# Gathering typed messages: the sum of the two message parts is placed one tile earlier in VectorE's program

## The chip, the cores and the metric

The kernel runs on one core of one Trainium2 chip. The metric is the device time of one execution in microseconds (us). The kernel before takes 3808.37 us, the median of 3 runs (3803.86 to 3809.11). The profile that is read here was taken of the execution of 3803.86 us; the span from its first to its last instruction is 3802.1 us.

## The reference

Four layers of a graph network run over 6250 nodes with 128 features and 100,000 edges, each followed by a residual and a layer norm. The change is in the third layer, which sends along each edge a message that depends on the edge's type:

```python
msg_input = jnp.concatenate([x[src], x[dst]], axis=-1)
all_msgs = jnp.einsum('ec,tch->eth', msg_input, Wmsg) + bmsg
messages = jnp.take_along_axis(all_msgs, edge_type[:, None, None], axis=1)[:, 0]
agg = jax.ops.segment_sum(messages, dst, num_segments=N)
agg = agg / jnp.maximum(count, 1.0)
h = jnp.concatenate([x, agg], axis=-1) @ Wupd + bupd
```

After it come a layer norm and a GELU, and the fourth layer. The code calls the third layer's gather "layer 2", counting from 0.

## The kernel before

**Edges in blocks, tiles of 512.** The edges lie sorted in blocks of `BLK` = 4, and 128 blocks make a tile of 512 edge slots. There are `TILES` = 258 tiles, worked off in `RR` = 43 turns of `RING` = 6. For each layer the kernel first gathers (each edge fetches a row of its source node, and the rows are scattered to DRAM in the order of the targets) and then reduces (rows are read back and summed by target node). Gathering is a product on TensorE: a one-hot matrix, made on VectorE, times the node rows in SBUF.

**The typed gather.** The messages of all nodes for the three types lie in SBUF as three bf16 parts (high, middle, low) of each float. For each tile `gather_typed` (L1382) runs 4 blocks x 3 types x 2 matmuls = 24 matmuls: L1391 multiplies the one-hot with the high and middle parts side by side, L1393 adds the low part onto the middle one. A tile's result takes two PSUM banks, one of `PAIRS` = 3 pairs (`pair_bank`), with 256 columns for each block: 128 of the high part, 128 of the rest.

**Who does what for tile r.**

- VectorE, `typed_hots` (L1824): three instructions (L1831) write the one-hots of tile r for the three types into one of two slots, `hots3[:, r % 2]`. So they wait for the semaphore `gathered` of tile r-2, whose one-hots lay in that slot; they count up `src_hots`.
- TensorE, `gather_typed`: waits for `src_hots` of tile r and for `staged` of tile r-3, whose PSUM pair it takes. After its 24 matmuls it counts up `gathered`. At the start of each turn it loads six addresses into registers (`loaded(at_msg, ...)`).
- ScalarE, `send_tiles(i)` (L957): waits for `gathered` of tile r and copies the rest part from PSUM to `node_rows` in `ring_raw` (L971), counts up `lesser_in`. In turns 1 to 7 it also runs 7 activations (L1057) behind the turn's last copy.
- VectorE, `join` (L1818): waits for `lesser_in` of its tile and adds the high part from PSUM to `node_rows` (L1822), counts up `staged`.
- GpSimd, `scatter_block` (L792): waits for `staged` of the tile and issues an indirect DMA of its 512 rows to `gbuf` (L796).
- SyncE loads the lanes from which the one-hots are made, three tiles at a time, into `zr` and `zt`, as soon as `src_hots` shows that three are used up.

**What sets the order.** Each engine works off its own program in the order written; between engines only semaphores hold. On VectorE the one-hots and the sums of all tiles stand in one line. In the kernel before `join` of tile r-2 stands behind the one-hots of tile r, and the last two sums stand behind the last turn:

```python
if r > 1 or not first_of(i):
    join(i, r - 2)
```

Of the kernel before, what the change touches and what calls it, by code (L numbers as in the profile page):

```python
# [53 lines left out]
RING = 6  # L54
RR = TILES // RING
# [41 lines left out]
def fills_before(stage, r):  # L97
    def of(s):
        if s[0] == "g":
            return EVEN if s[1] < 2 else RR  # L100
        if s[1] == 2:
            return RR if r % LANE_SETS == 0 else 0
        return (EVEN, ODD, 0)[r % LANE_SETS]

    return sum(of(s) for s in FILLS[:FILLS.index(stage)])
# [36 lines left out]
def first_of(i):  # L142

    return isinstance(i, int) and i == 0


class Chain:
# [18 lines left out]
    def link(self, ins):  # L166

        self.wait(self.mark(ins))
# [11 lines left out]
def gnn_kernel(nc, x, src, dst, edge_attr, edge_type, edge_weight, u, W0, b0, W1, b1, W2, b2,  # L180
               g0, bt0, g1, bt1, g2, bt2, L1W, L1b, Wmsg, bmsg, Wupd, bupd, gam2, bet2,
               W3, b3, gam3, bet3, out):
    with ExitStack() as ctx:
# [249 lines left out]
        def pair_bank(r):  # L433
            return banks(2 * (r % PAIRS), 2 * BLK * D).rearrange("p (j n) -> p j n", j=BLK)
# [1165 lines left out]
        def _(dve):  # L1600
# [214 lines left out]
            def source_hots(layer):  # L1815
                base = GATHERED[layer]

                def join(i, r):  # L1818
                    dve.wait_ge(lesser_in, i * RING + (r + 1))
                    dve.sem_inc(issued, 1)  # L1820
                    rows = node_rows[:, r % RING, :].rearrange("p (k w) -> p k w", k=BLK)[:, :, 0:D]
                    dve.tensor_tensor(rows, rows, pair_bank(r)[:, :, 0:D], ALU.add).then_inc(staged, 1)  # L1822

                def typed_hots(i):  # L1824
                    for r in range(RING):
                        if r % LANE_SETS == 0:
                            dve.wait_ge(rows_in[r], i * 16 + (16 * fills_before(("s", 2), r) + 16))
                            dve.sem_inc(issued, 1)
                        dve.wait_ge(gathered, i * RING + (base + RING - 2 + r + 1))
                        for t in range(TYPES):  # L1830
                            ins = dve.tensor_scalar(hots3[:, r % 2, t, :],  # L1831
                                                    lane_bc[r // LANE_SETS][:, r % LANE_SETS, :], row_t[:, t:t + 1], None,
                                                    ALU.is_equal)
                        ins.then_inc(src_hots, 1)
                        if r > 1 or not first_of(i):
                            join(i, r - 2)

                def one_hots(h, odd, beside=None):
                    i = h * 2 + odd
                    for r in range(RING):  # L1840
                        if r % LANE_SETS == 0:
                            dve.wait_ge(rows_in[r + odd], h * 16 + (16 * fills_before(("s", layer), r + odd) + 16))
                            dve.sem_inc(issued, 1)
                        dve.wait_ge(gathered, i * RING + (base + r + 1))
                        dve.tensor_tensor(hots[:, r, :], (lane_odd if odd else lane_bc)[r // LANE_SETS][:, r % LANE_SETS, :],  # L1845
                                          row_shown.broadcast_to([P, BLK * P]), ALU.is_equal).then_inc(src_hots, 1)
                        if beside is not None:
                            beside(i - 2, r)

                if layer != 2:  # L1850
                    link(dve.tensor_copy(row_shown, row_t[:, 1:2]))
                if layer == 2:
                    typed_hots(0)
                    with dve.Fori(1, RR) as i:
                        typed_hots(i)
                    for r in range(RING - 2, RING):
                        join(RR - 1, r)
                elif layer == 1:
                    with dve.Fori(0, ODD) as h:
                        for odd in range(2):  # L1860
                            one_hots(h, odd)
                    one_hots(ODD, 0)
                else:
                    for odd in range(2):
                        one_hots(0, odd)
                    dve.wait_ge(st["g3"]["z"], STEPS)
                    with dve.Fori(1, 1 + STEPS // 2) as h:
                        for odd in range(2):
                            one_hots(h, odd, own_terms)
                    one_hots(1 + STEPS // 2, 0, own_terms)  # L1870
                    one_hots(1 + STEPS // 2, 1)
                    with dve.Fori(2 + STEPS // 2, ODD) as h:
                        for odd in range(2):
                            one_hots(h, odd)
                    one_hots(ODD, 0)
# [131 lines left out]

            dve.wait_ge(lanes_ready, 3)
            source_hots(1)
            reduce(1, (sums_zero, 1))  # L2010
            mark(dve.tensor_scalar(sd[:, :], sums[:, :, D], 1.0, None, ALU.max))
# [73 lines left out]
            g2_results(STEPS - 1)  # L2085
            mid_part(GROUPS - 1)
            source_hots(2)
            dve.wait_ge(gathered, RING + GATHERED[3])
            reduce(2, (sums_zero, 2))
# [57 lines left out]
            with dve.Fori(0, STEPS) as i:  # L2147
                for j in range(Z_CUT):
                    g = i * STEP + j
                    ins = dve.tensor_scalar(tile(At, g), tile(X, g), small[:, 0, bass.ds(g, 1)],  # L2150
                                            small[:, 1, bass.ds(g, 1)], ALU.mult, ALU.add)
                ins.then_inc(st["g3"]["r"], 1)
            source_hots(3)
            dve.wait_ge(gathered, RING + GATHERED[3] + TILES)
            dve.wait_ge(x_normed, 2 * GROUPS + STEPS)
# [43 lines left out]
```

## Time and profile before

| | |
|---|---|
| median of 3 runs | 3808.37 us |
| the profiled execution's own time | 3803.86 us |
| its span | 3802.1 us |
| busy share of the span | TensorE 75%, VectorE 66%, GpSimd 49%, ScalarE 40% |
| the typed gather | 2201 to 2757 us of the span |
| TensorE busy in it | 528.88 of 556 us |
| VectorE busy in it | 394.79 us |
| ScalarE and GpSimd busy in it | 171.02 and 261.04 us |
| chain that ended last, 2190 to 2765 us | L1391 61.4%, L1393 30.6%, VectorE L1831 3.3%, issue 2.0% |

The times of engines are the busy time of their own instructions. A matmul's duration reaches from its start to its end in the array, and several run at once, so that the 3096 matmuls of L1391 and the 3096 of L1393 overlap; it is the distance between their starts that tells the pace. "Idle before" is the time in which an engine stood still ahead of an instruction, and the releaser is what ended the wait. A wait for several semaphores is put down to the one that came last by the profile. Register loads and branches do not count as busy.

### The profile page before, as it was taken

The numbers are of one execution on the slowest core, as the hardware profiler recorded it, in microseconds if no ns is written. First come the engines' busy times: TensorE is split into PE (matmuls) and PEld (weight loads), VectorE is DVE, ScalarE is ACT, GpSimd is POOL, SyncE is SP. The second block draws the span as 40 slices with busy tenths as digits, with TensorE's granted clock in tenths as the row PEclk, the third lists the DMA queues.
The fourth block names the chain that finished last, engine by engine and source line by source line (L and its number), as shares of the span: only waits on it lengthen the run. The fifth ranks groups of instructions, "written<-read, shape, count | busy, mean of one in ns | idle before, by whom it ended". The sixth has DMA issues, their size and how long they took to land.

```text
span 3802.1 us, 95408 instructions
## 1 busy us (share of the span) xinstructions
PE 2856.5 (75%) x23184; PEld 2443.4 (64%) x23185; DVE 2522.0 (66%) x7127; ACT 1513.0 (40%) x4309; POOL 1877.4 (49%) x2267
## 2 busy tenths in 40 slices
PE   8555544444449986877998889999999958787996
PEld 6323322222239955776998378888888947776994
DVE  7666666666657787554677677777766777554666
ACT  0111000000014445555675433222256347887665
POOL 4777777777753333777333344444432006774000
PEclk9999999999999998998998799999999979998998
DMA  6444444444449925886885034444367817886883
GB/s 217 151 141 147 149 143 144 148 148 141 147 160 289 292 74 175 278 279 212 287 295 165 9 133 166 166 169 171 128 211 225 287 40 263 277 280 198 284 282 121
DMA packets 419028, 721.53 MB, mean 190 GB/s; under 512 B 68624, under 2 KB 198169, under 8 KB 417932
## 3 DMA queue, kind: packets, MB, share of 16 engines
q1 hardware_dynamic: 330492, 494.35, 41.7%
q0 software_dynamic: 88464, 226.43, 15.9%
q14 instruction: 53, 0.43, 0.0%
q8 instruction: 19, 0.31, 0.0%
HBM read 481.26 MB, written 285.09 MB: 202 GB/s over the span
## 4 chain that ended last, share of the span: by engine, by line
PE 41%; POOL 23%; issue 13%; DMA 11%; DVE 5%; SPq 2%; ACT 2%; DVEq 1%; POOLq 1%; ACTq 0%
POOL slots L742 19%; PE ps L1357 18%; PE ps L1391 9%; DMA gbuf<-ring_raw,to_blk 8%; PE ps L1393 5%; POOL gbuf L796 3%; DMA ring_raw<-gbuf 3%; PE ps L1232 2%; PE ps L1438 1%; PE ps L1429 1%; SPq L493 1%; PE ps L1514 1%; PE ps L1403 1%; SPq L614 1%; ACT ring_raw L968 1%
## 5 line engine op out<-in xcount | busy, mean ns | idle before, releaser
L796 POOL DMA_INDIRECT gbuf<-ring_raw,to_blk x774 | 765.0, 988 | 738.3 <-DVE ring_raw L1822 284.1
L742 POOL DMA_INDIRECT slots<-ring_raw,idx_edges x782 | 751.2, 961 | 242.2 <-issue 242.2
L1357 PE MATMUL ps<-ring_raw,memory 128*128 128x128 f32 (+2 forms) x6576 | 787.3, 279 | 83.8 <-DVE memory L1790 49.6
L1357 PEld LDWEIGHTS ps<-ring_raw,memory 128*128 128x128 f32 x6576 | 765.3, 193 | 113.3 <-issue 65.0
L1790 DVE TENSOR_TENSOR memory<-dst_lane,lane_ids 128x512 f32<-128x512 f32 x774 | 541.8, 701 | 73.1 <-POOL dst_lane L760 51.9
L1268 PE MATMUL ps<-memory 128*49 128x343 bf16 (+6 forms) x784 | 263.5, 489 | 387.8 <-DVE memory L1686 386.4
L1391 PE MATMUL ps<-memory 128*128 x3096 | 526.3, 273 | 30.3 <-DVE memory L1831 25.4
L1393 PE MATMUL ps<-memory 128*128 x3096 | 520.2, 220 | 0.0
L1800 DVE TENSOR_TENSOR memory<-memory,ps 128x128 f32 (+2 forms) x1032 | 294.7, 286 | 315.9 <-PE ps L1357 300.6
L927 ACT ACTIVATE memory<-lane_ids,dst_lane 128x128 f32<-128x128 f32 x1032 | 331.0, 395 | 400.9 <-PE ps L1357 303.8
L1268 PEld LDWEIGHTS ps<-memory 128*49 128x49 bf16 x784 | 113.9, 159 | 530.3 <-DVE memory L1686 301.5
L1391 PEld LDWEIGHTS ps<-memory 128*128 128x128 bf16 x3096 | 303.2, 98 | 76.0 <-issue 39.8
L1403 PE MATMUL ps<-memory 128*128 x2064 | 268.7, 291 | 85.9 <-ACT ring_raw L968 49.7
L879 ACT COPY ring_raw<-memory 128x49 f32 (+1 forms) x112 | 26.0, 232 | 767.1 <-DMA slots<-ring_raw,idx_edges 767.0
L1403 PE MATMUL ps<-X,memory 128*128 x2064 | 265.5, 289 | 78.3 <-DVE memory L1845 35.3
L1403 PEld LDWEIGHTS ps<-memory 128*128 128x128 f32 x2064 | 254.0, 202 | 100.6 <-issue 99.0
L1403 PEld LDWEIGHTS ps<-X,memory 128*128 128x128 f32 x2064 | 250.7, 200 | 93.3 <-issue 92.5
L971 ACT COPY ring_raw<-ps 128x512 f32<-128x512 f32 x258 | 151.6, 587 | 389.3 <-PE ps L1393 389.1
L1393 PEld LDWEIGHTS ps<-memory 128*128 128x128 bf16 x3096 | 302.2, 98 | 4.8
L968 ACT ACTIVATE ring_raw<-ps,edge_w 128x128 f32<-128x128 f32 x1032 | 279.8, 404 | 63.0 <-issue 40.7
L1845 DVE TENSOR_TENSOR memory<-memory,ps 128x512 f32<-128x512 bf16 x252 | 173.8, 690 | 116.4 <-PE ps L1403 115.7
L1697 DVE SCALAR_TENSOR_TENSOR memory<-memory,ps 128x128 bf16<-128x128 int16 x784 | 217.5, 334 | 0.0
(275 smaller groups left out, 4516.7 us busy)
## 6 DMA issues: line engine op xcount, KB each, us to landing
ring_raw<-gbuf SPq DMA_DIRECT2D x669, 268.0 KB, 3.7
ring_raw<-in_edge_attr SPq DMA_DIRECT2D x111, 448.0 KB, 3.9
ring_raw<-slots SPq DMA_DIRECT2D x153, 272.0 KB, 4.0
zr<-lane_rows SPq DMA_DIRECT2D x87, 384.0 KB
zt<-lane_rows SPq DMA_DIRECT2D x87, 384.0 KB
memory<-lane_rows SPq DMA_DIRECT2D x84, 384.0 KB
memory<-slots SPq DMA_DIRECT2D x105, 272.0 KB, 3.7
memory<-gbuf SPq DMA_DIRECT2D x105, 268.0 KB, 3.8
```

The source lines that it names most:

```text
L742: pool.indirect_dma_start(edges, bass.IndirectOffsetOnAxis(idx_edges[0:n, u, j:j + 1], 0), edge_rows[0:n, u, j, :], None).then_inc(scatter ...
L796: pool.indirect_dma_start(gbuf, bass.IndirectOffsetOnAxis(to_blk[:, t:t + 1], 0), node_rows[:, r, :], None, bounds_check=NBLK - 1, oob_is_ ...
L927: ins = act.activation(hots[:, r, j * P:(j + 1) * P], lane_ids[:, :], ACT.Abs, bias=dst_lane[:, bass.ds(at, 1)], scale=-1.0)
L968: ins = act.activation(rows[:, j, 0:D], parts[:, j, :], ACT.Copy, scale=edge_w[:, bass.ds(at * BLK + j, 1)])
L1268: ins = pe.matmul(counts_of(s)[:, j * GROUPS:].rearrange("p (n g) -> p n g", g=GROUPS), hot2[:, u, 0, :, j], hot2[:, u, 1, :, j][:, None, ...
L1357: ins = pe.matmul(bank(r % 3, width), hots[:, r, j * P:(j + 1) * P], rows[:, j, 0:width], start=j == 0, stop=j == BLK - 1)
L1391: pe.matmul(to.rearrange("p (k d) -> p k d", d=D), hot, msgs[:, 0:2, bass.ds(at[r] + t * D, D)], start=t == 0, stop=False, skip_group_chec ...
L1393: ins = pe.matmul(to[:, D:2 * D], hot, msgs[:, 2, bass.ds(at[r] + t * D, D)], start=False, stop=t == TYPES - 1, skip_group_check=True)
L1403: ins = pe.matmul(bank(r)[:, j * P:(j + 1) * P], hots[:, r, j * P:(j + 1) * P], nodes[:, bass.ds(at[r], D)], start=True, stop=True)
L1697: ins = dve.scalar_tensor_tensor(out=junk[:, j, :], in0=key_bc[:, u, j * P:(j + 1) * P], scalar=key_f[:, bass.ds(r * CB + j, 1)], in1=earl ...
L1790: dve.tensor_tensor(hots[:, r, :].rearrange("p (k d) -> p k d", d=P), lane.broadcast_to([P, BLK, P]), lane_ids[:, None, :].broadcast_to([P ...
L1800: dve.tensor_tensor(to, to, bank(r % 3, width), ALU.add).then_inc(added, 1)
```

## The change

`join` of tile r-1, not r-2, stands behind the one-hots of tile r. The first sum comes in behind the second tile's one-hots, and a single sum is left behind the last turn. No instruction is added or taken away on any engine; the number of sums, one-hots, copies, matmuls and scatters stays 258 each (774 of L1831, 6192 matmuls). The semaphores and the values that are waited for stay the same for each tile.

```diff
@@ typed_hots @@
                         ins.then_inc(src_hots, 1)
-                        if r > 1 or not first_of(i):
-                            join(i, r - 2)
+                        if r or not first_of(i):
+                            join(i, r - 1)
...
                     with dve.Fori(1, RR) as i:
                         typed_hots(i)
-                    for r in range(RING - 2, RING):
-                        join(RR - 1, r)
+                    join(RR - 1, RING - 1)
```

VectorE's program where the typed gather begins, as the difference of the two. L1831 are one-hots (three for each tile, the first of them with the wait `gathered`), L1822 is a sum, `zr` holds the lanes of three tiles:

```order
 L1831 TENSOR_SCALAR memory<-zr,row_t 128x512 [waits rows_in0,gathered]
 L1831 TENSOR_SCALAR memory<-zr,row_t 128x512 x2
 L1831 TENSOR_SCALAR memory<-zr,row_t 128x512 [waits gathered]
 L1831 TENSOR_SCALAR memory<-zr,row_t 128x512 x2
+L1822 TENSOR_TENSOR ring_raw<-ring_raw,ps 128x4x128 [waits lesser_in]
 L1831 TENSOR_SCALAR memory<-zr,row_t 128x512 [waits gathered]
 L1831 TENSOR_SCALAR memory<-zr,row_t 128x512 x2
```

The sum of tile 0 now stands between the one-hots of tile 1 and those of tile 2; before, the first sum came behind the one-hots of tile 2. From there on every sum is one tile further ahead; inside the loop the rows read the same in both programs, with the tile's number in the sum one higher.

VectorE's program where the typed gather ends. L1854 is the loop's end, L1790 the first one-hots of the reduction that follows:

```order
 L1854 REGISTER_ALU
 L1854 COMPARE_AND_BRANCH
-L1822 TENSOR_TENSOR ring_raw<-ring_raw,ps 128x4x128 [waits lesser_in] x2
+L1822 TENSOR_TENSOR ring_raw<-ring_raw,ps 128x4x128 [waits lesser_in]
 L1790 TENSOR_TENSOR memory<-dst_lane,lane_ids 128x512 [waits products,gathered]
 L1790 TENSOR_TENSOR memory<-dst_lane,lane_ids 128x512 [waits products] x4
```

One sum instead of two is left behind the loop. The programs of the other engines are unchanged.

## Rows read from the trace of the kernel before

**Rows 1.** Busy time by stretch: us from the start, engines, granted clock, DMA share.

```profile
0.00:800.00 800.00, 413.08 (x2701) 265.95 (x2703) 543.35 (x2070) 80.61 (x273) 574.29 (x587) 1.00 0.48 154
...
2201.00:2757.00 556.00, 528.88 (x6192) 478.41 (x6192) 394.79 (x1029) 171.02 (x311) 261.04 (x257) 1.00 0.45 160
```

**Rows 2.** Waits, 2201 to 2757 us: us in total, times, longest.

```profile
ACT ring_raw L971 <- PE ps L1393: 389.1, 252, 8.7
...
DVE memory L1831 <- PE ps L1393: 156.4, 252, 3.9
PEld ps L1391 <- issue: 39.8, 43, 5.7
PE ps L1391 <- DVE memory L1831: 25.4, 19, 5.4
...
DVE ring_raw L1822 <- ACT ring_raw L971: 4.6, 6, 1.3
```

**Rows 3.** Groups by line, 2190 to 2765 us: busy us, mean ns, idle before.

```profile
L1391 PE MATMUL ps<-memory 128*128 x3096 | 526.3, 273 | 30.3 <-DVE memory L1831 25.4 <-issue 3.4
...
L1822 DVE TENSOR_TENSOR ring_raw<-ring_raw,ps 128x512 f32<-128x512 f32 x258 | 177.4, 688 | 4.8 <-ACT ring_raw L971 4.6
L971 ACT COPY ring_raw<-ps 128x512 f32<-128x512 f32 x258 | 151.6, 587 | 389.3 <-PE ps L1393 389.1
L1831 DVE TENSOR_SCALAR memory<-zr,row_t 128x512 bf16<-128x512 bf16 x387 | 117.9, 362 | 102.7 <-PE ps L1393 102.7
```

**Rows 4.** Timeline of VectorE in a turn: start us, us, what, idle before.

```profile
2507.67 0.88 DVE L1831 TENSOR_SCALAR memory<-zt,row_t 128x512 bf16<-128x512 bf16 x3 [0.46 <-PE ps L1393]
2508.50 0.69 DVE L1822 TENSOR_TENSOR ring_raw<-ring_raw,ps 128x512 f32<-128x512 f32 x1
2509.65 0.88 DVE L1831 TENSOR_SCALAR memory<-zr,row_t 128x512 bf16<-128x512 bf16 x3 [0.46 <-PE ps L1393]
...
2511.63 0.88 DVE L1831 TENSOR_SCALAR memory<-zr,row_t 128x512 bf16<-128x512 bf16 x3 [0.46 <-PE ps L1393]
...
2514.12 1.00 DVE L1831 TENSOR_SCALAR memory<-zr,row_t 128x512 bf16<-128x512 bf16 x3 [0.97 <-PE ps L1393]
...
2522.04 0.88 DVE L1831 TENSOR_SCALAR memory<-zr,row_t 128x512 bf16<-128x512 bf16 x3 [0.46 <-PE ps L1393]
...
2524.02 0.88 DVE L1831 TENSOR_SCALAR memory<-zr,row_t 128x512 bf16<-128x512 bf16 x3 [0.46 <-PE ps L1393]
2524.86 0.69 DVE L1822 TENSOR_TENSOR ring_raw<-ring_raw,ps 128x512 f32<-128x512 f32 x1
2527.57 0.88 DVE L1831 TENSOR_SCALAR memory<-zr,row_t 128x512 bf16<-128x512 bf16 x3 [2.02 <-PE ps L1393]
```

**Rows 5.** Timeline of ScalarE, the same stretch.

```profile
2509.75 0.59 ACT L971 COPY ring_raw<-ps 128x512 f32<-128x512 f32 x1 [1.39 <-PE ps L1393]
...
2527.73 0.59 ACT L971 COPY ring_raw<-ps 128x512 f32<-128x512 f32 x1 [3.02 <-PE ps L1393]
```

**Rows 6.** Timeline of TensorE across the end of a turn.

```profile
2509.39 0.22 PE L1393 MATMUL ps<-memory 128*128 x1
2509.45 0.27 PE L1391 MATMUL ps<-memory 128*128 x1
...
2511.37 0.22 PE L1393 MATMUL ps<-memory 128*128 x1
2511.75 0.28 PE L1391 MATMUL ps<-memory 128*128 x1 [0.16 <-issue]
```

**Rows 7.** Timeline of TensorE at the end of the next turn.

```profile
2525.15 0.28 PE L1391 MATMUL ps<-memory 128*128 x1 [1.17 <-DVE memory L1831]
...
2525.45 0.28 PE L1391 MATMUL ps<-memory 128*128 x1
```

**Rows 8.** Timeline, all engines, an early turn in which the sum waits for the copy.

```profile
2229.22 2.80 ACT L1057 ACTIVATE X<-X,nmr,rstd  x7
...
2231.93 0.56 ACT L971 COPY ring_raw<-ps 128x512 f32<-128x512 f32 x1
...
2232.63 0.69 DVE L1822 TENSOR_TENSOR ring_raw<-ring_raw,ps 128x512 f32<-128x512 f32 x1 [0.51 <-ACT ring_raw L971]
```

**Rows 9.** Timeline, a later stage: two VectorE instructions with no wait between.

```profile
3151.25 0.68 DVE L1845 TENSOR_TENSOR memory<-zr,ps 128x512 f32<-128x512 bf16 x1
3151.85 0.34 DVE L1926 TENSOR_SCALAR X<-X,rstd,nmr  x1
```

## The prediction, made before the changed kernel ran

> **What bounds the kernel now.** I read the busy times by stretch first. In the typed gather, 2201 to 2757 us, TensorE is busy 528.88 of 556 us and VectorE 394.79 [rows 1]. Then the waits of that stretch [rows 2]: ScalarE and VectorE wait for TensorE's L1393 252 times each, and only 19 waits of TensorE are put down to VectorE. So TensorE sets the pace, and VectorE has slack. How much, the timeline shows [rows 4]: VectorE is released by one tile after another at 2507.67 and 2509.65, a pace of 1.98 us. In each it spends 0.88 on three one-hots and 0.69 on a sum, and then stands idle for 0.46. The groups [rows 3] say the same of the whole stage: sums 688 ns, copies 587 ns, one-hots 362 ns each, and only 4.8 us of waiting ahead of the sums.
>
> In that order no sum stands ahead of anything that TensorE needs soon. When tile r-2 is done, the one-hots of tile r start at once and are ready 0.88 us later; TensorE, then in tile r-1, needs them after 1.98 us. ScalarE's copy of tile r-2 runs beside the one-hots and the sum follows. TensorE's other wait, `staged` of tile r-3, is older still.
>
> Besides the tiles there are the ends of the 43 turns, where TensorE reloads its addresses. 258 x 1.98 is 511 us, the stage takes 556, so the ends cost some 45 us. They alternate: at 2511.37 the last matmul of a turn starts and at 2511.75 the next turn's first [rows 6], at the next end the first starts at 2525.15 after 1.17 us of idle time [rows 7], 1.13 us behind VectorE's release of 2524.02 [rows 4]. The profile names L1831 there, but the one-hots needed were begun at 2522.04 and done by 2522.92, so TensorE waits for its own program (the releaser `issue` in rows 2 is the same thing: 43 times, 39.8 us).
>
> **What the change does.** The sum of tile r-1 stands behind the one-hots of tile r and ahead of those of r+1. It waits for ScalarE's copy of r-1, and that for TensorE's end of r-1. So the one-hots of r+1, which need only a free slot, queue behind a wait for the tile that TensorE just ended, a copy and a sum, while TensorE has only tile r to work on. The chain from the release by r-1 (the time at which VectorE starts in the kernel before) to the start of r+1 on TensorE is:
>
> - release to start of the copy: 2509.65 to 2509.75, 0.10 us [rows 4, 5]
> - the copy: 0.59 [rows 5]
> - its end to the start of the sum: 2231.93 + 0.56 to 2232.63, 0.14 [rows 8]
> - start of the sum to start of the one-hots behind it, without a wait between: 0.60, as 3151.25 to 3151.85, where the first lasts 0.68 [rows 9]; bounds 0.60 to 0.69, the sum's whole length
> - three one-hots: 0.88 [rows 4]
> - their end to TensorE's start: no row shows this, since TensorE never waits for them here. The nearest are VectorE's reaction to TensorE, 2511.37 + 0.22 to 2511.63, 0.04 [rows 4, 6], and ScalarE to VectorE, 0.14 [rows 8]. I take 0.05, bounds 0 and 0.14.
>
> The sum is 2.36 us. In a continuous run TensorE starts tile r+1 about 0.20 us ahead of the release by r, as the first matmul at 2509.45 against VectorE's 2509.65 [rows 4, 6], which is 1.98 - 0.20 = 1.78 us behind the release by r-1. So tile r+1 starts 0.58 us late.
>
> A stop costs more than its length. From the first matmul after one to the release by the same tile it takes 2511.75 to 2514.12, 2.37 us, and 2525.15 to 2527.57, 2.42 us, against 0.20 + 1.98 = 2.18 in a continuous run [rows 4, 6, 7]: the first matmuls of L1391 lie 0.30 us apart, not 0.17. I take 2.40. Release by r-1 to release by r+1 is then 2.36 + 2.40 = 4.76 instead of 3.96: **0.80 us more for a tile that is stopped.**
>
> Not every tile is. When r+1 has been stopped, the release by r+1 comes 2.78 us behind that by r, while the one-hots of r+2, behind the sum of r, are ready 2.31 us behind it, and TensorE wants them after 2.58. So stopped and unstopped tiles take turns. In a turn of six the end of the turn gives VectorE extra time before tile 1 (the release by tile 0 comes 2.49 or 3.55 us behind that by tile 5 of the turn before [rows 4]), so tile 1 goes free, tile 2 is stopped, 3 free, 4 stopped, 5 free. For tile 2 the copy starts 0.16 behind the release, not 0.10 (2527.57 to 2527.73 [rows 4, 5]), so its stop costs 0.86. Tile 0 meets the turn's end: where TensorE would start 0.12 us behind the release (2511.63 to 2511.75), that is 2.10 behind the release by tile 4, and the one-hots come at 2.36, 0.26 late; where it would start 1.13 us behind, they are early.
>
> **The sum.** 43 turns x (0.80 + 0.86) = 71.4 us. Half the turn ends, 21 x 0.26 = 5.5. In the seven turns with activations, ScalarE is occupied for 2.80 us behind the turn's last copy [rows 8], so the copy of tile 0 starts 0.10 + 0.59 + 2.80 = 3.49 us behind the release by tile 5; that is 0.57 late where the turn's end is short (2.75 + 0.17 = 2.92), three times, 1.7 us. Together 79 us. The last sum of the stage waits for the last copy as before, so nothing is gained at the end. The profiled execution took 3803.86 us, which makes 3883; the median of the runs is 4.5 us above it, which makes 3887. Between them I predict 3886 us.
>
> What I cost at nothing: the scatters come earlier by some 2 us relative to their tile, and what waits for them, ScalarE's copy into the same slot six tiles later, waits for TensorE alone in rows 2 and 3. The lanes are loaded three tiles ahead, and tiles get longer, not shorter. The granted clock stays at 1.00, the upper level (2.4 GHz): the stretch 0 to 800 us has TensorE busy 413.08 of 800 us at 1.00 [rows 1], with more idle time than 0.6 us in 4.8.
>
> On the step from sum to one-hots, rows 9 show a VectorE instruction that starts 0.08 us before the one ahead of it ends, and the one-hots' last and the sum overlap by 0.05 (2524.02 + 0.88 against 2524.86 [rows 4]). The Trainium skill, in VectorE: DVE Perf Modes, section The DRAIN you can't avoid, says that "the next op does not start until the 8-stage pipe empties". By that rule the one-hots would start at the sum's end, 0.09 us later, 2.5 times in a turn, some 10 us more in all and a time of 3896. By the rows the overlap stands, and the sum keeps to them.
>
> **Rivals.**
>
> 1. *The stop is mostly hidden.* If the handovers cost nothing (0.69 sum, 0.59, 0.88: 2.16 us) and TensorE makes up its slow start, a stopped tile loses 2.16 - 1.78 = 0.38 us, 86 times 0.38 = 33 us: 3841. With 2.36 and no slow start it is 86 x 0.58 + 5.5 = 55: 3863. For it: matmul ends are modelled, so the 0.20 is soft. Against it: the two restarts above, both slow.
> 2. *The turns' ends don't break the pattern.* If three tiles in every turn are stopped in full, also tile 0 behind its address load (the load starting only when the stopped program gets there), it is 129 x 0.80 = 103: 3911. For it: the load is in TensorE's own program. Against it: in rows 6 half the loads are nearly hidden.
> 3. *Faster.* The 25.4 us in 19 waits of TensorE on L1831 [rows 2] could be true waits, for `staged` of tile r-3 at a turn's start, because VectorE runs late there. Then a sum one tile earlier frees them: 3808 - 25 = 3783. It decides if the sum is late when TensorE starts a turn. Against it: that sum ended two tiles earlier, and VectorE had been idle 0.46 us in each [rows 4].
> 4. *The change doesn't do what it says*, the one-hots still run first: no change, 3808. The order of VectorE's program speaks against it.
>
> **How the numbers follow.** The forecast (60 to 95 us more, which takes in the bounds 0 to 0.14 of the last handover and the rule above) has a chance of 0.72, rival 1 0.12, rival 2 with anything slower still 0.11, rival 3 0.02, rival 4 and other ways to no change 0.03. The range 3850 to 3920 leaves out the lower part of rival 1, the long end of rival 2 and rivals 3 and 4. A measurement of this kernel tells 0.2%, some 8 us, from no change: slower by more 0.95, within 0.03, faster 0.02.
>
> **What would show it.** In the new trace the sums L1822 wait for L971 (some 1 us in most tiles, 200 us or more in all), and TensorE waits for L1831 about 100 times. Releases by tiles come 1.98 and 2.8 us apart in turn. The gather takes some 635 us instead of 556, TensorE's busy time grows little, and everything before and after keeps its length. The forecast is wrong if TensorE has fewer than 80 or more than 130 such waits, if the stopped tiles lose other than 0.8 us, if the clock leaves 1.00, or if another stage moves by more than 5 us.

## The result and the profile after

| | before | changed |
|---|---|---|
| median of 3 runs | 3808.37 us (3803.86 to 3809.11) | 3914.29 us (3910.37 to 3915.84) |
| span of the profiled execution | 3802.1 us | 3915.6 us |
| the typed gather, first to last copy L971 | 550.07 us | 654.84 us |

The changed kernel is slower: the ratio to the kernel before is 1.028, 95% interval 1.0256 to 1.0303. The forecast was 3886 us in a range of 3850 to 3920. The direction, the chain behind the stops and the tiles that are stopped within a turn came as forecast. The cost of a stop and that of the turn's end were put too low, 79 us in all where 106 came; the forecast's own band of 60 to 95 us was missed, and the wider range was met 6 us below its upper end.

By stretch, the kernel after (columns as in rows 1):

```profile
0.00:2203.00 2203.00, 1457.74 (x10282) 1160.12 (x10283) 1456.18 (x4475) 674.24 (x1952) 1305.69 (x1675) 0.97 0.56 181
2203.00:2863.00 660.00, 560.20 (x6192) 480.36 (x6192) 379.80 (x1027) 170.58 (x309) 250.01 (x257) 1.00 0.40 134
2863.00:3915.00 1052.00, 877.17 (x6710) 812.64 (x6710) 672.70 (x1627) 667.31 (x2049) 310.48 (x336) 0.92 0.69 223
```

105 of the 113 us between the two spans lie in the typed gather. It begins 2 us later. The part behind its last copy takes 1053.6 us instead of 1046.7, and among the kernels below, which don't touch it, it varies from 1047 to 1055. The granted clock is 1.00 over the gather, the upper level. VectorE is busy for 15 us less than in rows 1, with nearly as many instructions in the window (1027 against 1029): it works no more, it only stands at another place.

The waits of the gather, the kernel after (as rows 2):

```profile
ACT ring_raw L971 <- PE ps L1393: 494.0, 254, 8.7
...
DVE ring_raw L1822 <- ACT ring_raw L971: 280.2, 258, 4.7
PEld ps L1391 <- issue: 132.4, 129, 5.7
PE ps L1391 <- DVE memory L1831: 87.0, 118, 5.4
```

The row to look at is VectorE's, L1822. In rows 2 the sums waited for the copy 6 times, 4.6 us; now every one of the 258 does, 280.2 us. VectorE's 156.4 us of waiting for TensorE ahead of the one-hots are gone, and in their place TensorE waits for the one-hots 118 times where it was 19. Of these, 86 are the stops of tiles 2 and 4 in the 43 turns; the other 32 stand at turns' ends, where most of them are waits for the address load, as below. VectorE's idle time has moved from a place where nobody wanted the next instruction to one ahead of the instruction that TensorE wants.

One stopped tile, the kernel after, all three engines (timeline; start, length, instruction, idle before):

```profile
2503.74 0.59 ACT L971 COPY ring_raw<-ps 128x512 f32<-128x512 f32 x1 [2.43 <-PE ps L1393]
2504.47 0.69 DVE L1822 TENSOR_TENSOR ring_raw<-ring_raw,ps 128x512 f32<-128x512 f32 x1 [1.54 <-ACT ring_raw L971]
2505.08 0.87 DVE L1831 TENSOR_SCALAR memory<-zt,row_t 128x512 bf16<-128x512 bf16 x3
2505.72 0.59 ACT L971 COPY ring_raw<-ps 128x512 f32<-128x512 f32 x1 [1.39 <-PE ps L1393]
...
2506.19 0.28 PE L1391 MATMUL ps<-memory 128*128 x1 [0.60 <-DVE memory L1831]
...
2508.67 0.59 ACT L971 COPY ring_raw<-ps 128x512 f32<-128x512 f32 x1 [2.36 <-PE ps L1393]
2510.65 0.59 ACT L971 COPY ring_raw<-ps 128x512 f32<-128x512 f32 x1 [1.40 <-PE ps L1393]
2513.90 0.59 ACT L971 COPY ring_raw<-ps 128x512 f32<-128x512 f32 x1 [2.66 <-PE ps L1393]
2515.82 0.59 ACT L971 COPY ring_raw<-ps 128x512 f32<-128x512 f32 x1 [1.34 <-PE ps L1393]
2518.81 0.59 ACT L971 COPY ring_raw<-ps 128x512 f32<-128x512 f32 x1 [2.40 <-PE ps L1393]
```

Read from the top: copy 2503.74, sum 0.14 behind its end, one-hots 0.61 behind the sum's start, ready at 2505.95, TensorE at 2506.19 after 0.60 us of idle time, and its copy at 2508.67. A copy follows the release by its tile (the time at which VectorE starts in the kernel before) by 0.10 us, so the distance between two copies is the pace of the tiles: 1.98, 2.95, 1.98, 3.25 (the turn's end), 1.92, 2.99. Over the whole gather, the mean distance of a tile's copy from the one ahead of it is:

| step to | before | changed | more, all turns |
|---|---|---|---|
| tile 1 | 1.86 | 1.92 | 2.6 us |
| tile 2 | 1.98 | 3.01 | 44.2 us |
| tile 3 | 1.98 | 1.98 | 0.2 us |
| tile 4 | 1.98 | 2.94 | 41.2 us |
| tile 5 | 1.98 | 1.99 | 0.3 us |
| tile 0 (turn's end) | 3.08 | 3.47 | 16.3 us |

These steps, formed from the starts of all 258 copies in each trace, are the measure of most that is below. They add up to the 104.8 us of the stage, and they separate a few microseconds of effect from the variation of the other stages.

### The profile page after: what moved, and what is told of

Same layout as the page of the kernel before. It is cut to its first block, busy times and chain, and to the rows that moved or that the text cites. A ratio compares the mean times of both kernels' runs of the same rounds, so it can differ in the third digit from the quotient of the medians.

```text
span 3915.6 us, 95408 instructions
## 1 busy us (share of the span) xinstructions
PE 2895.1 (74%) x23184; PEld 2453.1 (63%) x23185; DVE 2508.7 (64%) x7127; ACT 1512.1 (39%) x4309; POOL 1866.2 (48%) x2267
## 4 chain that ended last, share of the span: by engine, by line
PE 34%; POOL 22%; issue 16%; DMA 11%; DVE 8%; ACT 4%; SPq 2%; DVEq 2%; POOLq 1%; ACTq 0%
POOL slots L742 18%; PE ps L1357 17%; DMA gbuf<-ring_raw,to_blk 8%; PE ps L1391 5%; DMA ring_raw<-gbuf 3%; POOL gbuf L796 3%; DVE memory L1831 3%; PE ps L1393 2%; ACT ring_raw L971 2%; PE ps L1232 2%; PE ps L1403 2%; PE ps L1438 1%; PE ps L1429 1%; SPq L493 1%; SPq L614 1%
## 5 line engine op out<-in xcount | busy, mean ns | idle before, releaser
L796 POOL DMA_INDIRECT gbuf<-ring_raw,to_blk x774 | 754.4, 975 | 860.5 <-DVE ring_raw L1822 401.9
L1391 PE MATMUL ps<-memory 128*128 x3096 | 552.9, 274 | 103.7 <-DVE memory L1831 87.0
L1790 DVE TENSOR_TENSOR memory<-dst_lane,lane_ids 128x512 f32<-128x512 f32 x774 | 541.5, 700 | 73.8 <-POOL dst_lane L760 51.1
L1393 PE MATMUL ps<-memory 128*128 x3096 | 536.7, 220 | 0.0
L1391 PEld LDWEIGHTS ps<-memory 128*128 128x128 bf16 x3096 | 302.9, 98 | 169.6 <-issue 132.4
L1822 DVE TENSOR_TENSOR ring_raw<-ring_raw,ps 128x512 f32<-128x512 f32 x258 | 177.6, 688 | 280.2 <-ACT ring_raw L971 280.2
L971 ACT COPY ring_raw<-ps 128x512 f32<-128x512 f32 x258 | 151.4, 587 | 494.0 <-PE ps L1393 494.0
L1403 PE MATMUL ps<-memory 128*128 x2064 | 270.4, 293 | 86.5 <-DVE memory L1845 41.1
```

Of the source, the lines that this page charges most:

```text
L796: pool.indirect_dma_start(gbuf, bass.IndirectOffsetOnAxis(to_blk[:, t:t + 1], 0), node_rows[:, r, :], None, bounds_check=NBLK - 1, oob_is_ ...
L971: act.copy(rows[:, :, 0:D], pair_bank(r)[:, :, D:2 * D]).then_inc(lesser_in, 1)
L1391: pe.matmul(to.rearrange("p (k d) -> p k d", d=D), hot, msgs[:, 0:2, bass.ds(at[r] + t * D, D)], start=t == 0, stop=False, skip_group_chec ...
L1393: ins = pe.matmul(to[:, D:2 * D], hot, msgs[:, 2, bass.ds(at[r] + t * D, D)], start=False, stop=t == TYPES - 1, skip_group_check=True)
L1403: ins = pe.matmul(bank(r)[:, j * P:(j + 1) * P], hots[:, r, j * P:(j + 1) * P], nodes[:, bass.ds(at[r], D)], start=True, stop=True)
L1790: dve.tensor_tensor(hots[:, r, :].rearrange("p (k d) -> p k d", d=P), lane.broadcast_to([P, BLK, P]), lane_ids[:, None, :].broadcast_to([P ...
```

## The experiments

**Theory A**: a sum costs nothing in itself; it costs a stop of the tile whose one-hots stand behind it, unless that tile has extra time. Its rival **B**: bringing a sum forward costs about the same wherever it stands, 106 us / 258 = 0.41 us. Three kernels bring forward only some of the sums. Their edit, with the tiles in `EARLY_SUMS` = (5,), (2,) or (1, 3, 5), against the kernel before (the sums left behind the last turn are adapted to it):

```diff
-                        if r > 1 or not first_of(i):
+                        if r - 2 + RING not in EARLY_SUMS and r - 2 not in EARLY_SUMS and (r > 1 or not first_of(i)):
                             join(i, r - 2)
+                        if (r - 1) % RING in EARLY_SUMS and (r or not first_of(i)):
+                            join(i, r - 1)
```

**Only tile 5's sum.** 

> Only the sum of each turn's tile 5 is one tile early, the other five stand as in the kernel before. Theory A (a sum costs something only when the tile behind it on TensorE is stopped by it; a stop costs 0.97 us): behind this sum stand the one-hots of tile 1, which has the turn's end as extra time, so at most the short turn ends lose some 0.4 us each: 0 to 10 us more than before. Theory B (each early sum costs the same, 106 us / 258 = 0.41 us): 43 x 0.41 = 18 us more.

Measured: 3822.20 us, ratio to before 1.0031 (1.0016 to 1.0045); the gather 559.96 us, 9.9 more. The only step that grew is that to tile 1, from 1.86 to 2.10 in the mean, and that in some of the turns: 17 of the last 35 stay at 1.92, 16 take about 2.4. That is theory A with its loss at every second turn's end, at the upper edge of what it expected; in whole runs it is 12 us, 2 more than expected.

**Only tile 2's sum.** 

> Only the sum of each turn's tile 2 is one tile early. Theory A: tile 4 is stopped in every turn, 43 x 0.96 = 41 us more than before, with the distance from tile 3's to tile 4's copy at 2.94 us and all others as before. Theory B: 18 us more.

Measured: 3855.27 us, ratio 1.0107 (1.0078 to 1.0135); the gather 594.64 us, 44.6 more. Its copies (timeline of ScalarE):

```profile
2504.61 0.59 ACT L974 COPY ring_raw<-ps 128x512 f32<-128x512 f32 x1 [1.39 <-PE ps L1396]
2506.59 0.59 ACT L974 COPY ring_raw<-ps 128x512 f32<-128x512 f32 x1 [1.39 <-PE ps L1396]
2509.54 0.59 ACT L974 COPY ring_raw<-ps 128x512 f32<-128x512 f32 x1 [2.36 <-PE ps L1396]
2511.52 0.59 ACT L974 COPY ring_raw<-ps 128x512 f32<-128x512 f32 x1 [1.39 <-PE ps L1396]
```

The third copy, tile 4's, comes 2.95 us behind tile 3's, the others 1.98. One sum in six makes 43% of the loss; B falls.

**Tiles 1, 3 and 5.** 

> Only the sums of tiles 1, 3 and 5 are one tile early, so sums stand in pairs behind the one-hots of tiles 2, 4 and 0. Theory A: tiles 3 and 5 are stopped in every turn instead of 2 and 4, 43 x 2 x 0.97 = 83 us more than before, and 0 to 10 us for tile 1 at the turn's end. Theory B: half of the sums, 53 us more.

Measured: 3913.62 us, ratio 1.0266 (1.0238 to 1.0293); the gather 650.32 us, 100.2 more. Half the sums cost nearly the whole loss. The stops sit at tiles 3 (2.96) and 5 (2.95) instead of 2 and 4, 84 us of it, as A has it. Of the other 16 us, 3.5 are tile 1's, which A allowed for. The 13 that are left A had not: the turn's end costs 3.40 instead of 3.08 us, though here no sum stands between the one-hots of tile 5 and those of tile 0. The same excess at the turn's end is in the changed kernel.

**The chain itself.** ScalarE's copy, one link of it, is shortened in the changed kernel; three quarters of the low parts are left out:

```diff
-                            act.copy(rows[:, :, 0:D], pair_bank(r)[:, :, D:2 * D]).then_inc(lesser_in, 1)
+                            act.copy(rows[:, 0:1, 0:D], pair_bank(r)[:, 0:1, D:2 * D]).then_inc(lesser_in, 1)
```

> The changed kernel with ScalarE's copy of each tile (L971) cut from four blocks to one, which leaves out three quarters of the low parts. Theory A (the chain copy, sum, one-hots decides): the copy is some 0.3 us shorter (0.59 to about 0.30), each of the 86 stops and up to 43 turn ends lose that much less: 25 to 37 us less than the changed kernel, 3877 to 3889 us. Rival (a stop costs a fixed restart of TensorE, whatever its length): within 5 us of the changed kernel's 3914.

Measured: 3896.05 us, and the gather 627.19 us, 27.7 less than in the changed kernel. The copy takes 266 ns (median) instead of 587. The step to tile 2 falls by 0.31 to 2.70, that to tile 4 by 0.32 to 2.62: each stop loses what the chain lost. The step to tile 0 stays at 3.46. So the stops are the chain's, and the excess at the turn's end isn't. In whole runs it is 18 us and not 28, outside the 25 to 37 that were expected; in the profiled execution the stages ahead of the gather took longer (its first copy is at 2216.52, not 2207.14).

**The turn's end.** TensorE's loop in the gather is unrolled by two with one load of twelve addresses, in both kernels:

```diff
-                def gather_typed(i):
-                    at = loaded(at_msg, None, i, PE, (GROUPS - 1) * D * TYPES)
+                def gather_typed(i, at):
...
-                    with pe.Fori(0, RR) as i:
-                        gather_typed(i)
...
+                    with pe.Fori(0, ODD) as h:
+                        at = addresses(h * (2 * RING), 2 * RING)
+                        gather_typed(h * 2, at[0:RING])
+                        gather_typed(h * 2 + 1, at[RING:])
+                    gather_typed(RR - 1, addresses((RR - 1) * RING, RING))
```

> The changed kernel with TensorE's loop in the typed gather unrolled by two: one load of twelve addresses ahead of twelve tiles, not two loads of six. In the changed kernel the step from tile 5's to tile 0's copy takes 3.47 us in the mean against 1.98 within a turn, and 3.08 in the kernel before. Theory L (TensorE's address load and loop end cost the excess, and in the changed kernel the load also starts later since the program no longer runs ahead): the middle step falls to 1.98, or to at most 2.9 where tile 0 is then stopped by its one-hots like tiles 2 and 4; stage 13 to 31 us shorter than the changed kernel's 654.8. Theory O (the excess is the late one-hots of tile 0): the middle step stays at 3.4 and the stage within 5 us.

Measured: 3900.61 us, the gather 641.39, 13.4 less than in the changed kernel. At the 21 turn ends that no longer have a load the step is 3.03 us (from 2.91 up): tile 0 is now stopped like tiles 2 and 4, its one-hots being the last thing it waits for. Where the load stayed it is 3.23. Both theories held a part: in the changed kernel the two causes cover each other, and taking the load away leaves the late one-hots, while the short copy left the load.

> The same unrolling in the kernel before. Theory L: the middle step falls from 3.08 to 1.98 us, 21 x 1.1 = 23 us less than before, about 3786 us. Rival (fetching TensorE's instructions at the loop's end makes the excess, and there are as many to fetch): within 5 us of before.

Measured: 3781.04 us, **faster than both kernels**, ratio to before 0.9926 (0.9909 to 0.9942); the gather 520.19 us, 29.9 less. Without a load the turn's end is 2.20 us in the mean, nearly a step like any other. In the kernel before the ends took 3.50 and 2.66 in turn; here the long ones are the ends that lost their load, and those that kept it still take 2.68, as the short ones did. The edit takes away a loop end together with each load, and no run separates the two.

What makes the changed kernel's turn ends longer shows in the loads themselves: TensorE's register loads of `at_msg`, in the view of one source line, with count, then min/median/max in ns, then the first and last start in us. First three single loads: those of the two ends in rows 6 and 7, and one of the changed kernel.

```profile
L493 PEldq TENSOR_LOAD <-at_msg x1: 914/914/914, 2510.4 to 2510.4; - x1
L493 PEldq TENSOR_LOAD <-at_msg x1: 1970/1970/1970, 2522.8 to 2522.8; - x1
L493 PEldq TENSOR_LOAD <-at_msg x1: 2311/2311/2311, 2524.4 to 2524.4; - x1
```

At all 42 turn ends of either kernel the load starts 0.9 us ahead of the turn's last matmul, so the stops don't make it start later. In the kernel before TensorE's first matmul always follows 0.34 to 0.39 us behind the load's end; in the changed kernel it does so at 38 ends, and at 4 it waits for the one-hots. So the length of the load sets the turn's end. In the kernel before it is 0.9 and 1.9 us in turn (means of every second load), which are the short and the long ends; in the changed kernel it is 1.4 and 2.1. All 43 loads of each kernel:

The kernel before:

```profile
L493 PEldq TENSOR_LOAD <-at_msg x43: 815/1317/2139, 2200.4 to 2741.9; - x43
```

The changed kernel:

```profile
L493 PEldq TENSOR_LOAD <-at_msg x43: 816/1655/2315, 2202.2 to 2845.9; - x43
```

Only tile 2's sum early (early2):

```profile
L496 PEldq TENSOR_LOAD <-at_msg x43: 826/1184/1874, 2203.2 to 2788.2; - x43
```

Sums 1, 3 and 5 early (early_odd):

```profile
L496 PEldq TENSOR_LOAD <-at_msg x43: 822/1652/2317, 2202.6 to 2841.8; - x43
```

The short copy (copy1_after):

```profile
L493 PEldq TENSOR_LOAD <-at_msg x43: 818/1657/2316, 2211.7 to 2828.5; - x43
```

One load of twelve, the kernel before (double_before):

```profile
L1408 PEldq TENSOR_LOAD <-at_msg x22: 830/924/1347, 2201.6 to 2713.4; - x22
```

The median goes with the turn's end: 1.18 to 1.33 us in the kernels with a step of 3.07 to 3.12 into tile 0, 1.65 to 1.66 in those with 3.40 to 3.47 (touter2_after, below, has 1.66 and 3.34, with a faster restart). The mean over the 42 ends grows from 1.38 to 1.78 us, and 0.40 us x 42 is 17 us, all of the 16. Why the same load takes longer behind a turn with two stops, and why it alternates, is not shown.

**What stands behind TensorE's wait.** The changed kernel's tile starts 0.24 us behind its one-hots' end and its first matmuls lie wide apart. In its program, register operations stand behind the wait. The stop at 2506.19 has two of them between the one-hots' end at 2505.95 and the first matmul, one at TensorE's second wait and one for the first matmul's address (views of one source line, windows 2505.9 to 2506.3 and 2506.0 to 2506.15):

```profile
L1386 PEldq ALU_OP  x1: 32/32/32, 2506.0 to 2506.0; - x1
L1391 PEldq FUSED_REGOPS  x1: 42/42/42, 2506.1 to 2506.1; - x1
```

Two kernels move them. The first changes the order of TensorE's two waits:

```diff
-                        pe.wait_ge(src_hots, i * RING + (base + r + 1))
                         pe.wait_ge(staged, i * RING + (base + r + 1 + RING - PAIRS))
+                        pe.wait_ge(src_hots, i * RING + (base + r + 1))
```

> The changed kernel with TensorE's two waits of a tile in the other order: staged first, src_hots second, so one register operation less stands behind the wait that releases it. In the changed kernel it takes 0.23 us from the end of the one-hots to TensorE's first matmul, where 0.05 was predicted. Theory R (register operations behind the wait are part of it): 0.05 to 0.1 us less for each of 86 stops, 4 to 9 us less in the stage. Rival (all of it is the semaphore's way): the stage within 2 us of 654.8.

Measured: 3917.75 us, the gather 654.30, 0.5 less: the stage says nothing moved. The steps say otherwise. Tiles 2 and 4 are 0.09 and 0.05 shorter, and tiles 3 and 5 are 0.07 longer each and take it back. From the one-hots' end to the first matmul it takes 0.14 us at tile 2 instead of 0.23, as theory R had it, but still 0.24 at tile 4. So at tile 2 part of the handover is indeed the operation behind the wait, and the order of waits is no way to gain it.

The second makes the types TensorE's outer loop, first as a plain exchange of the two loops:

```diff
-                        for j in range(BLK):
-                            to = pair_bank(r)[:, j, :]
-                            for t in range(TYPES):
+                        for t in range(TYPES):
+                            for j in range(BLK):
+                                to = pair_bank(r)[:, j, :]
```

> The changed kernel with the types as TensorE's outer loop and the blocks as its inner one, so that of the six matmuls that need an address operation two stand at the tile's start, two in its first third and two in its second, not all six at its start. Theory R (a stop costs more than its length since TensorE's program must do those six operations first, and the first matmuls lie 0.25 to 0.30 us apart, not 0.17): the restart gets some 0.1 us shorter, 86 x 0.1 = 9 us less in the stage, and the steps to tiles 2 and 4 fall from 3.01 and 2.94 to 2.91 and 2.84. Rival (the slow start is in the matmul pipe): within 2 us.

Measured: 3897.25 us, the gather 633.93. In this form each block's start of accumulation falls into a bank in which the block beside it has already begun, and its result lacks part of the sums, so the time alone is used. The mended form, whose result has them, starts once in each bank:

```diff
-                                          start=t == 0, stop=False, skip_group_check=True)
+                                          start=t == 0 and j % 2 == 0, stop=False, skip_group_check=True)
```

> The changed kernel with the types as TensorE's outer loop as in touter_after, and the accumulation started once in each PSUM bank, not once for each block, so that all parts are kept. Times as touter_after: stage about 634 us against 654.8, steps to tiles 2 and 4 of 2.83 and 2.77 us, about 3896 us.

Measured: 3896.78 us, the gather 634.79, 20.1 less than in the changed kernel. Steps to tiles 2 and 4: 2.83 and 2.76 us, both 0.18 shorter; to tile 0 3.34, 0.13 shorter. The first matmuls after a stop, touter_after (timeline of TensorE):

```profile
2504.95 0.28 PE L1391 MATMUL ps<-memory 128*128 x1 [0.68 <-DVE memory L1831]
2505.08 0.23 PE L1393 MATMUL ps<-memory 128*128 x1
2505.14 0.27 PE L1391 MATMUL ps<-memory 128*128 x1
...
2505.31 0.27 PE L1391 MATMUL ps<-memory 128*128 x1
```

In the changed kernel a stopped tile starts like this:

```profile
2521.25 0.28 PE L1391 MATMUL ps<-memory 128*128 x1 [0.60 <-DVE memory L1831]
...
2521.50 0.28 PE L1391 MATMUL ps<-memory 128*128 x1
```

The matmuls of L1391 lie 0.19 and 0.17 us apart instead of 0.25. So the slow restart is the six address operations standing together at the tile's start, nearly all of it (0.18 of 0.20 us), and not the matmuls' pipe. Twice as much came as was expected.

**One tile later.** The sum of tile r-3 behind the one-hots of tile r:

```diff
-                        if r > 1 or not first_of(i):
-                            join(i, r - 2)
+                        if r > 2 or not first_of(i):
+                            join(i, r - 3)
...
-                    for r in range(RING - 2, RING):
+                    for r in range(RING - 3, RING):
```

> The sum of tile r-3 behind the one-hots of tile r, one tile later than in the kernel before. The sum that frees the PSUM banks of tile r then ends some 1.52 us behind the release by tile r-2 and reaches TensorE's program at 1.75, just ahead of the 1.78 at which TensorE starts tile r. Theory P (a tile's price is its stop; besides, a turn's end costs more where TensorE's program can no longer run ahead of its array): no step within a turn grows by more than 0.1 us, the step into tile 0 grows from 3.08 toward 3.4, 5 to 15 us more than before. Rival (the turn's end costs more only where a tile of the turn was stopped): the stage within 3 us of before.

Measured: 3814.73 us, ratio 1.0016 (1.0004 to 1.0028); the gather 555.18 us, 5.1 more. The steps to tiles 2 and 4 grow by 0.08 and 0.04, now because TensorE's banks come free so late that the tile's address operations hardly run ahead (the first starts some 0.2 us ahead of the tile's first matmul, in the kernel before 0.6 to 0.8): the first matmul is in time, and from the fifth on they are late. The turn's end stays at 3.08 with a load of 1.33 us (median). The half of theory P about the turn's end falls: waiting just in time doesn't lengthen it. So distance two, the kernel before, is the right one of three.

**Toward a better kernel.** Two more go on from double_before. With the mended loop order:

> The kernel before with one load of twelve addresses for two turns (double_before, 3781 us) and the types as TensorE's outer loop. TensorE is stopped only at the 21 ends of its loop, where the restart gets 0.1 to 0.2 us shorter: 2 to 5 us less than double_before, 3776 to 3779. Rival (address operations early in each tile cost something in the running stream too): 10 us less or more.

Measured: 3776.21 us, ratio to before 0.9903 (0.9885 to 0.9921), the fastest here; the gather 516.59 us, 3.6 less than in double_before, within what was expected of shorter restarts alone. And with three turns to a load instead of two (`at` of eighteen, `pe.Fori(0, RR // 3)`):

> The kernel before with one load of eighteen addresses for three turns: 14 loop ends where double_before has 21 and the kernel before 42. If each loop end with its load costs 1.0 to 1.4 us, as 550.1 - 520.2 = 30 us for 21 of them says, another 7 fewer give 7 to 10 us less than double_before's 3781, 3771 to 3774. Rival (fetching the longer loop's instructions takes the gain back): no less than 3781.

Measured: 3826.98 us, ratio 1.0045 (1.0027 to 1.0064), slower than before; the gather 562.41. At the 28 ends without a load the steps are 2.20 and 2.28, as in double_before, but at the 14 loop ends they are 5.64 in the mean, 3.5 and some 7.8 us in turn. Its copies around one (timeline of ScalarE), and its loads:

```profile
2403.84 0.59 ACT L971 COPY ring_raw<-ps 128x512 f32<-128x512 f32 x1 [1.39 <-PE ps L1392]
2411.74 0.59 ACT L971 COPY ring_raw<-ps 128x512 f32<-128x512 f32 x1 [7.31 <-PE ps L1392]
```

```profile
L1408 PEldq TENSOR_LOAD <-at_msg x15: 822/2095/5213, 2205.1 to 2760.1; - x15
```

The rival's time came, no less than 3781, but not its cause. The loop's body has three times the instructions, and one would think of fetching them. The profile has a kind of DMA packets named `instruction`; from 2260 to 2755 us, over six of the seven long loads, there are six (queue, kind, packets, MB, share of 16 engines), as many as in the kernel before:

```profile
q14 instruction: 6, 0.05, 0.0%
```

So no such packets of its own come with the long loads. A fetch that leaves no packet isn't excluded; what makes them long stays open. Part of the long step is another thing: behind the load of 5.2 us the tile runs at a lower granted clock (columns as in rows 1).

```profile
2400.00:2402.60 2.60, 2.60 (x35) 2.41 (x33) 2.14 (x8) 1.06 (x2) 1.46 (x2) 1.00 0.49 178
2408.10:2411.60 3.50, 3.47 (x27) 2.95 (x28) 0.02 (x1) 0.00 (x0) 0.00 (x0) 0.62 0.00 0
```

It fell after TensorE had stood still for 4.4 us. That 0.62 is a mean of the two levels: the matmuls of L1390 lie 0.32 us apart up to 2410.66 and 0.16 from 2410.88 on. From the first matmul to the copy it takes 3.6 to 4.2 us at the seven long ends and 2.6 at the short ones, so the lower clock adds 1.0 to 1.6 us to each, some 9 us in all; the whole gather is 12 us longer than in the kernel before. In that kernel and in the changed one TensorE stands still for at most 1.6 us between tiles once the gather is under way, and the clock stays up.

## Why the prediction was right, and where it was off

1. *TensorE bounds, VectorE has slack.* Right: 1.98 us remain at every tile within a turn that isn't stopped.
2. *The chain.* Release to copy 0.10, copy 0.59, to the sum 0.14, to the one-hots 0.61 (forecast 0.60), one-hots 0.87: all as forecast. By the rule of the Trainium skill that was weighed (VectorE: DVE Perf Modes, section The DRAIN you can't avoid) the one-hots would have started at the sum's end, 0.69 behind its start. The same section adds that a next operation that is not held starts earlier, and the trace agrees with that: 2504.47 to 2505.08, 0.61, so here the two overlap.
3. *The handover from VectorE to TensorE*: taken as 0.05, bounded by 0.14, measured 0.24 (2505.95 to 2506.19). **This is the step that failed.** It was bounded by handovers to VectorE, whose waiting instruction carries the wait itself; on TensorE register operations stand between the wait and the first matmul. 0.19 us x 86 stops is 16 us; the steps show 14 (85.4 against 71.4), as the restart was 0.02 shorter than forecast. That is half of the 26 us that were missing in the stage.
4. *The restart*: 2.40 us, measured 2506.19 to 2508.57 (the copy less 0.10), 2.38. Right in size; the cause, not given in the forecast, was found in the address operations.
5. *Which tiles stop*: 2 and 4, free 1, 3 and 5. Right, and shown by moving the stops to 4 alone, and to 3 and 5. A stop cost 0.96 to 1.03 instead of 0.80 to 0.86, by point 3.
6. *The turn's end*: 5.5 + 1.7 us forecast, 16.3 measured, 9 us more. The forecast had the wrong path here: late one-hots at every second end, while the trace has 4 ends of 42 at which they come last. A longer address load (1.38 to 1.78 us in the mean) was not in the sum; that it costs about twice what was put down for the one-hots is no merit of the forecast. Rival 2 named the load, though not that it would itself grow. The step to tile 1, 2.6 us in all, was put at nothing.
7. *What was cost at nothing*: the clock stayed at 1.00. VectorE's waits in the gather are all for ScalarE's copy, none for the lanes. TensorE's 118 waits lie within the 80 to 130 named. The gather of 655 us, where 635 was said, does not answer to the forecast, and by its own tests the size of a stop was wrong (0.96 to 1.03, not 0.8), as was the bound of 5 us on other stages (7 us behind the gather, within what that part varies by itself).

The rivals: the hidden stop (3841 to 3863) fell, since neither the handovers nor the restart cost nothing. Rival 2's 3911 is nearer to the 3914.29 measured than the forecast is, but by luck: it had three stops of 0.80 in a turn and a load that starts late; there were two of 0.96 to 1.03, and the load starts no later than before. The waits of TensorE that the faster rival took for true ones stayed, and the fourth, no change, fell: all 258 sums now wait for the copy.

## What to carry to other kernels

On an engine that serves two others in program order, an instruction that waits for recent work must not stand ahead of one that the bounding engine needs next: add up wait, handovers and both instructions, and compare with the time at which the bounding engine needs the result. Here that is 2.55 us as measured (from the release at 2503.64, 0.10 ahead of the copy, to TensorE's start at 2506.19) against 1.78 us, a step of 1.98 less the 0.20 by which TensorE starts a tile ahead of the release by the one before, and this decided the case; VectorE's mean load (394.79 of 556 us, 71%) told nothing of it. To price a stop, look at what stands between the wait and the first work in the waiting engine's program, and at what its first work does besides.

## What the runs showed that was not expected

- A stop of TensorE costs 0.24 us of handover and 0.20 us of slow restart on top of its length; 0.18 of the restart is the address operations, which cost nothing in a running stream (1.98 us in both loop orders).
- The same register load of six addresses takes 0.8 to 2.3 us, its median 1.32, or 1.66 with two stops in the turn ahead of it, and in the kernel before short and long ones alternate.
- One load and loop end for twelve tiles takes 30 us off the gather; one for eighteen puts 12 us on it, with some 9 us lost to the lower granted clock behind the long loads.
